# Four parts of a gated-attention kernel rearranged: f32r products and an early load in the token stage, written-out loops, local inputs made ready ahead, and a new order in the early windows

## Chip, cores and metric

One core of a Trainium2 chip runs the whole kernel in one launch. The metric is device time in microseconds (us), the median of several runs. The engines are TensorE (PE), VectorE (DVE), ScalarE (ACT), GpSimd (POOL) and SyncE (SP); SP issues nearly all DMAs.

## What is computed

The input x has 4 sequences of 1024 tokens with 256 features. With xn its layernorm, the result is x + s · silu(f):

```python
xn = layernorm(x)
q, k, v = split(xn @ w_qkv.T, 3)                   # 16 heads of 16
s = softmax(rope(q) @ rope(k).T / 4) @ v @ w_out.T # global, over 1024 tokens
for l in range(2):                                 # f, from xn
    q, k, v = split(shift_token(xn) @ wqkv[l], 3)  # 8 heads of 64
    q, k = rotary_xpos(l2norm(q) * q_scale[l], l2norm(k) * k_scale[l])
    xn = xn + local_attention(q, k, v) @ wo[l]     # windows of 128 tokens and the one before
    xn = xn + gated_gelu_ffn(layernorm(shift_token(xn)))
```

## The kernel before

The program is three blocks that run one after the other; inside a block each engine has its own list of instructions and they meet at semaphores. An "f32r" product takes a value split into a high and a low part and makes three products of 32-bit operands (high·high, high·low, low·high) in place of the f32 product, which appears as two records per operand pair.

**Token preparation** (`prepare_tokens`). Four batches of 8 tiles of 128 tokens, two half batches c of 512 columns in each batch. DVE normalises x (L183 to L195), PE transposes it (L285), ACT copies it to `xs` (L252) and POOL copies `xs` on to `xnt` (L150), the residual that the local layers read. For each tile PE projects q and k, 512 columns wide (L296), and v, 256 wide (L299), as f32 products; DVE makes the rotary terms (L208 to L210), POOL adds them (L162), PE turns them (L307), ACT takes the high part (L269) and DVE the low part (L216). SP stores q, k (L105) and v (L109) for each half batch. On PE a tile's projection is followed by the transposes of the tile before it; the transposes of the next half batch stand behind tile 2 and those of the next batch behind tile 7.

**Global attention** (`global_attention`). 32 stacks of two heads, in 8 iterations of 4. For a stack, PE makes scores for row maxima (L549) and DVE reduces them (L669, joined at L678); the maxima go by DMA into rows of the stack's query tensor (L437). Then PE makes the transposed scores (L576), ACT the exponentials (L737) and PE the products with v (L592). The maxima of one stack are made while the scores of the one before it run. At the start SP loads four stacks (8 DMAs each, L419 to L428), then v (L431), then copies raw weights of the local layers (L820, L821), then places the first row maxima (L437). DVE fills rows of ones in the key tensors (L710), reduces all maxima of stack 0 and half of stack 1's. The body of an iteration is written out on PE; on DVE and ACT iterations 1 to 6 are a hardware loop, as they are on SP and POOL.

**Local layers** (`local_layers`). Groups g of four windows w, W = 4g + w; each window passes through stages in different steps. In the first two groups (W 0 to 7) the feed-forward part has no work yet, and there the global output is finished: DVE inverts the softmax sums (L1658) and divides the output by them (`divide`, L1654), PE projects it (`project_o`, L1283) and ACT copies the result out (`take_s`, L1497). SP loads output and inverse sums of chunk c once `divide` of chunk c − 1 is done (L1415, L1417). The order in such a window before the change:

```python
# PE:  project q, k | turn_probs, project v, values | turn_qk | scores(W, 0) | project_o(W-1) | scores(W, 1)
# DVE: rotate | divide(W-1) | [take_next] | mask_and_max 0, 1 | normalise 0, 1
# ACT: ... | take_s(W-1) | exponentials(W)
```

Before its first window, DVE splits the first chunk of the input into high and low (`take_h`, L1625 and L1628), and scales two tables of rotary factors: the one of layer 0 there and the one of layer 1 in group 2 (`scale_tables`, L1875). SP loads the tables and the scales at the block's start (L1397, L1400).

## Time and profile before

| | us |
|---|---|
| median of 3 runs | 2303.22 (2302.21 to 2305.33) |
| the profiled execution | 2310.06 |
| its span | 2308.3 |
| PE busy in the span | 2197.8 (95%) |
| DVE busy | 1620.2 (70%) |
| ACT busy | 1375.1 (60%) |
| POOL busy | 614.2 (27%) |

The times of instructions come from the profiled execution and count from the start of its span. Ends of matmuls are modelled, so lengths of neighbours on PE overlap, and start-to-start distances say more than busy lengths. In a timeline a row gives start, length, engine, line, operation, tiles and shapes, the number of neighbouring instructions put into one row, and in brackets how long the engine had been idle and what released it. "PEclk" is the granted clock as a share of 2.4 GHz.

### The profile page before, as it was taken

Reading aid. Unit: us, or ns where it says so; the run is one execution under the profiler, and the core shown is the slowest. Engines: PE = TensorE matmul, PEld = TensorE weight load, DVE = VectorE, ACT = ScalarE, POOL = GpSimd, SP = SyncE. Lnnn points to the kernel's source line nnn. Section 1 sums busy time; section 2 is a strip of 40 time slices with the busy share of each in tenths; the row PEclk is TensorE's granted clock in tenths of the full one; section 3 lists DMA queues with packets and bytes.
Section 4 is the critical chain, followed back from the end, with each engine's and each line's share of the span. In section 5 each row is a group of like instructions: output and inputs, shape, how many; then the busy total and the mean of one; then the engine's idle time right before and its main releaser. Section 6 shows DMA issues by size and latency. Waiting matters only on the chain.

```text
span 2308.3 us, 43409 instructions
## 1 busy us (share of the span) xinstructions
PE 2197.8 (95%) x14592; PEld 1287.6 (56%) x14592; DVE 1620.2 (70%) x3785; ACT 1375.1 (60%) x2547; POOL 614.2 (27%) x493
## 2 busy tenths in 40 slices
PE   7869999999999987989999999999999999999998
PEld 4533333334333335656766766756766766766755
DVE  5767999999999936666566665656666665655635
ACT  2214888888888864645655645645655645655633
POOL 4521300000000005423333333323333233333302
PEclk9975999999999998999999999999999999999999
DMA  4575111122211112210000000000010000000122
GB/s 139 181 236 173 57 57 57 56 66 66 66 47 57 43 63 94 95 37 1 1 0 0 0 0 0 27 1 1 9 37 1 1 0 0 0 0 0 55 92 73
DMA packets 76984, 108.96 MB, mean 47 GB/s; under 512 B 14204, under 2 KB 49360, under 8 KB 76752
## 3 DMA queue, kind: packets, MB, share of 16 engines
q1 hardware_dynamic: 76864, 107.30, 14.6%
q8 instruction: 82, 1.34, 0.2%
q14 instruction: 38, 0.31, 0.0%
HBM read 68.74 MB, written 43.95 MB: 49 GB/s over the span
## 4 chain that ended last, share of the span: by engine, by line
PE 51%; DVE 2%; issue 1%; ACT 1%; DVEq 0%; ACTq 0%
PE ffn L1199 24%; PE l_ps_o L1157 5%; PE ring L1145 5%; PE ring L1185 4%; PE ps_v L1132 3%; PE ps_q L1132 3%; PE ps_k L1132 2%; PE ring L1169 2%; PE ring L1187 1%; DVE l_probs L1675 1%; PE ring L1188 0%; ACT k_ring L1481 0%; DVE l_probs L1687 0%; ACT l_probs L1489 0%; PE ps_k L1221 0%
## 5 line engine op out<-in xcount | busy, mean ns | idle before, releaser
L669 DVE TENSOR_REDUCE maxima<-ps_m 128x1 f32<-128x512 f32 x1024 | 629.7, 683 | 30.7 <-PE ps_m L549 26.7
L737 ACT ACTIVATE probs<-ps_st 128x1024 f32<-128x1024 f32 x512 | 521.0, 1025 | 172.0 <-PE ps_st L576 152.8
L549 PE MATMUL ps_m<-k_st,q_st 48*128 48x512 f32 x1024 | 398.2, 472 | 19.8 <-DMA k_st<-ks 15.6
L576 PE MATMUL ps_st<-q_st,k_st 50*128 50x512 f32 x1024 | 373.3, 450 | 2.3 <-DMA q_st<-max_rows 1.9
L1489 ACT ACTIVATE l_probs<-l_probs,l_neg_max 128x256 f32<-128x256 f32 x512 | 254.0, 498 | 194.8 <-DVE l_neg_max L1675 194.8
L592 PE MATMUL ps_o<-probs,v_st 128*32 128x256 f32 x4096 | 327.4, 398 | 0.1
L1675 DVE CUSTOM_DVE_ANT_1 l_probs<-ring,l_mask 128x256 f32<-128x256 f32 x384 | 140.1, 421 | 198.5 <-PE ring L1185 198.0
L576 PEld LDWEIGHTS ps_st<-q_st,k_st 50*128 50x128 f32 x1024 | 157.2, 189 | 198.4 <-issue 176.5
L1468 ACT COPY p_turned<-ring 128x512 f32<-128x512 f32 x256 | 140.4, 599 | 163.7 <-PE ring L1145 163.5
L1094 POOL TENSOR_SCALAR clipped<-sumsq 128x16 f32<-128x16 f32 x64 | 16.1, 252 | 765.7 <-DVE sumsq L1642 765.7
L549 PEld LDWEIGHTS ps_m<-k_st,q_st 48*128 48x128 f32 x1024 | 169.4, 193 | 53.0 <-DVE maxima L669 31.3
L1096 POOL TENSOR_TENSOR inv_norm<-clipped,halves 128x16 f32<-128x16 f32 x64 | 187.5, 2930 | 5.3
L592 PEld LDWEIGHTS ps_o<-probs,v_st 128*32 128x32 f32 x4096 | 84.7, 109 | 172.9 <-ACT probs L737 110.3
L1758 DVE SCALAR_TENSOR_TENSOR hidden<-ffn,b_l,gate 128x512 f32<-128x512 f32 x96 | 71.9, 749 | 145.2 <-PE ffn L1199 70.8
L1199 PE MATMUL ffn<-hidden,w_l 128*128 128x512 f32 x384 | 172.9, 600 | 0.0
L1687 DVE TENSOR_SCALAR l_probs<-l_probs,l_inv_total 128x256 f32<-128x256 f32 x512 | 166.2, 388 | 4.5
L1098 POOL TENSOR_TENSOR rope_a<-rope_a,rope_b 128x1024 f32<-128x1024 f32 x64 | 156.9, 2452 | 0.0
L1145 PE MATMUL ring<-l_ident,l_probs 128*128 128x128 f32 x1024 | 142.6, 280 | 13.6 <-DVE l_probs L1687 13.6
L1157 PE MATMUL l_ps_o<-p_turned,v_ring 128*64 128x128 f32 x2048 | 149.2, 283 | 5.2 <-ACT p_turned L1468 5.2
L508 POOL TENSOR_TENSOR max_hl<-row_max,zeros 128x16 fp32r<-128x16 f32 x32 | 7.1, 221 | 542.3 <-DVE row_max L678 542.3
L1157 PEld LDWEIGHTS l_ps_o<-p_turned,v_ring 128*64 128x64 f32 x2048 | 109.9, 138 | 66.0 <-issue 53.4
L1104 POOL TENSOR_TENSOR qk_n<-rope_a,inv_norm 128x1024 f32<-128x1024 f32 x64 | 123.1, 1924 | 84.4 <-PE ring L1169 74.1
(192 smaller groups left out, 3879.7 us busy)
## 6 DMA issues: line engine op xcount, KB each, us to landing
qs<-split SPq DMA_DIRECT2D x16, 512.0 KB, 3.5
ks<-split SPq DMA_DIRECT2D x16, 512.0 KB, 5.1
q_st<-qs SPq DMA_DIRECT2D x64, 128.0 KB, 2.5
k_st<-ks SPq DMA_DIRECT2D x64, 128.0 KB, 3.2
o<-o_sb SPq DMA_DIRECT2D x32, 256.0 KB, 2.4
hidden<-o SPq DMA_DIRECT2D x17, 256.0 KB, 6.5
x_in<-in_L_attn_x_dram SPq DMA_DIRECT2D x8, 512.0 KB, 5.6
v<-v_sb SPq DMA_DIRECT2D x16, 256.0 KB, 4.7
```

The costliest lines, as they stand in the source:

```text
L549: nc.tensor.matmul(bank(base, use)[:, :], q_st[u][r, qt * P:(qt + 1) * P], k_st[u][r, h * CH:(h + 1) * CH], start=True, stop=True).then_in ...
L576: mm = nc.tensor.matmul(ps_st[j][:, h * CH:(h + 1) * CH], k_st[u][r, kt * P:(kt + 1) * P], q_st[u][r, h * CH:(h + 1) * CH], start=True, st ...
L592: mm = nc.tensor.matmul(ps_o[r:r + 32, q], v_st[:, kt, 2 * u + j, :], probs[:, kt % 4, j, h * CH + q.start:h * CH + q.stop], start=(kt == ...
L669: nc.vector.tensor_reduce(maxima[:, par, side(e), tile + e // 4, e % 2:e % 2 + 1], bank(base, k + e)[:, :], AX_X, ALU.max).then_inc(m_used, 1)
L737: nc.scalar.activation(probs[:, kt % 4, j, :], ps_st[j][:, :], ACT.Exp, scale=float(G_DIM) ** -0.5).then_inc(exp_done, 1)
L1096: nc.gpsimd.tensor_tensor(inv_norm[:, :], clipped[:, :], halves[:, :], ALU.pow).then_inc(inv_done, 1)
L1132: mm = nc.tensor.matmul(bank[:, :], h[a][:, k, w * P:(w + 1) * P], wt.wqkv[b][:, k, n * INNER:(n + 1) * INNER], start=(e == 0), stop=(e == ...
L1145: mm = nc.tensor.transpose(ring[(PT + p) % 2][:, (2 * j + s) * P:(2 * j + s + 1) * P], probs[:, 2 * p + j, s * P:(s + 1) * P], wt.ident[:, :])
L1157: mm = nc.tensor.matmul(ps_o[j * HDIM:(j + 1) * HDIM, p * P:(p + 1) * P], v_ring[:, slot, head * HDIM:(head + 1) * HDIM], p_turned[:, p % ...
L1199: mm = nc.tensor.matmul(ffn[bank][:, :], a, b, start=(n == 0), stop=(n == len(operands) - 1))
L1489: nc.scalar.activation(probs[:, head, :], probs[:, head, :], ACT.Exp, bias=neg_max[:, head:head + 1], scale=-1.0, accum_out=total[:, head: ...
L1687: ins = nc.vector.tensor_scalar(probs[:, head, :], probs[:, head, :], inv_total[:, head:head + 1], None, ALU.mult)
```

## The change

1. **Token preparation.** The weights are split into two f32r parts kept in buffers of the local layers (ACT the high one, DVE the low one); PE waits for both before its first transposes. The projection becomes six f32r products for q and k and six for v per tile. ACT makes four copies of a half batch (to `xnt` and to the high part of `xs`) in place of two; DVE makes the low part of `xs` (`x_low`, two instructions per half batch); POOL no longer copies to `xnt`. The next batch's transposes stand behind tile 6. SP stores v ahead of q and k.
2. **First stack.** Its eight loads are issued in the first stage, and the rows of ones are set by POOL, whole key tensors at once; for stacks 1 to 3 POOL first waits for all stores.
3. **Loops.** The hardware loops of DVE and ACT in global attention are written out.
4. **Start of the local layers** (`Start`). SP loads tables and scales behind the first iteration of global attention; DVE scales both tables and splits the first input at the end of its list there, into the tensors of stack 0.
5. **Early windows.** `project_o` stands behind both halves of the scores, `divide` behind both `mask_and_max`, `take_s` behind the exponentials.

```diff
@@ -39,7 +39,45 @@
...
+class Stacks:
...
+    def set_ones(self, pool, u):
+        self.nc.gpsimd.memset(self.k[u][:, :].bitcast(F32), -1.0).then_inc(self.ones, 1)
+
+    def load(self, sp, i, u, first=False):
+        qs_dram, ks_dram = self.dram
+        for j in range(2):
+            head, at = 2 * u + j, self.BLOCK * j
+            src = qs_dram[bass.ds(i, 1), head, :, :, :].rearrange("o d s n -> (o d s) n")
+            sp.dma_start(self.q[u][at:at + self.PAIRS, :].bitcast(F32), src).then_inc(self.arrived[u], 16)
+            if first:
+
+                sp.wait_ge(self.ones, u + 1)
+            src = ks_dram[bass.ds(i, 1), head, :, 0, :].rearrange("o d n -> (o d) n")
+            sp.dma_start(self.k[u][at:at + self.PAIRS, :].bitcast(F32),
+                         src.unsqueeze(1).broadcast_to([G_DIM, 2, L])).then_inc(self.arrived[u], 16)
+            for dst, dram, s in ((self.q, qs_dram, 0), (self.k, ks_dram, 1)):
+                src = dram[bass.ds(i, 1), head, :, s, :].rearrange("o d n -> (o d) n")
+                sp.dma_start(dst[u][at + self.PAIRS:at + self.TERMS, :].bitcast(F32), src).then_inc(self.arrived[u], 16)
+
@@ -48,6 +86,9 @@
...
+
+
+        w_parts = [w[:, :, 0:3 * D] for w in wt.wqkv]
@@ -55,7 +96,7 @@
...
-        xs = sb("xs", [P, 2, KD, CH])
+        xs = [sb("xs_high", [P, 2, KD, CH], F32R), wt.w1[0][:, :, 0:2 * CH].rearrange("p k (c n) -> p c k n", c=2)]
@@ -98,15 +144,15 @@
...
+                    sp.wait_ge(v_copied, 8 * i + 4 * c + 4)
+                    for f in range(KD):
+                        dst = v_dram[bass.ds(2 * i + f, 1), c * 4:c * 4 + 4, :, :].rearrange("o t p n -> p (o t) n")
+                        sp.dma_start(dst, v_sb[:, c, :, f * P:(f + 1) * P]).then_inc(stored[c], 16)
                     sp.wait_ge(low_done, 8 * i + 4 * c + 4)
                     for part, dram in ((0, qs_dram), (1, ks_dram)):
                         for f in range(KD):
                             dst = dram[bass.ds(2 * i + f, 1), :, :, :, c * CH:(c + 1) * CH].rearrange("o h d s n -> (o h d) s n")
                             sp.dma_start(dst, split[:, c, 2 * part + f, :, :].bitcast(F32)).then_inc(stored[c], 16)
-                    sp.wait_ge(v_copied, 8 * i + 4 * c + 4)
-                    for f in range(KD):
-                        dst = v_dram[bass.ds(2 * i + f, 1), c * 4:c * 4 + 4, :, :].rearrange("o t p n -> p (o t) n")
-                        sp.dma_start(dst, v_sb[:, c, :, f * P:(f + 1) * P]).then_inc(stored[c], 16)
@@ -124,6 +170,10 @@
...
+                for c in range(2):
+
+                    sp.wait_ge(stored[c], 16 * STORES)
+                stacks.load(sp, 0, 0, True)
@@ -144,15 +194,12 @@
...
-                        pool.wait_ge(xs_done, 4 * i + 2 * c + 2)
-                        apart(pool, pool_passed)
-                        for k in range(KD):
-                            nc.gpsimd.tensor_copy(xnt[:, k, bass.ds(2 * i + c, 1), 1:].rearrange("p o n -> p (o n)"),
-                                                  xs[:, c, k, :]).then_inc(xnt_done, 1)
                         if c == 0:
 
+                            pool.wait_ge(xnt_done, 4 * i + 2)
+                            apart(pool, pool_passed)
                             nc.gpsimd.tensor_copy(xnt[:, :, bass.ds(2 * i + 1, 1), 0:1].rearrange("p k o n -> p k (o n)"),
-                                                  xs[:, 0, :, CH - 1:]).then_inc(xnt_done, 1)
+                                                  xnt[:, :, bass.ds(2 * i, 1), CH:].rearrange("p k o n -> p k (o n)")).then_inc(edge_done, 1)
@@ -170,6 +217,7 @@
...
                     wt.clear(nc)
+                stacks.set_ones(pool, 0)
@@ -216,8 +264,20 @@
...
+                def x_low(i, c):
+                    for k in range(KD):
+                        dve.wait_ge(xs_high, 4 * i + 2 * c + k + 1)
+                        src = xnt[:, k, bass.ds(2 * i + c, 1), 1:].rearrange("p o n -> p (o n)")
+                        nc.vector.tensor_tensor(xs[1][:, c, k, :], src, xs[0][:, c, k, :], ALU.subtract).then_inc(xs_done, 1)
+
                 def body(i, first, last):
+                    if first:
+                        x_low(i, 0)
                     for t in range(TILES):
+                        if t == 3:
+                            x_low(i, 1)
+                        if t == TILES - 1 and not last:
+                            x_low(i + 1, 0)
                         rotate(i, t, first)
@@ -235,6 +295,9 @@
...
                 dve.wait_ge(consts_in, 48)
+                for k in range(KD):
+                    dve.wait_ge(w_high, k + 1)
+                    nc.vector.tensor_tensor(w_parts[1][:, k, :], wqkv[:, k, :], w_parts[0][:, k, :], ALU.subtract).then_inc(w_low, 1)
@@ -245,11 +308,11 @@
                 def take_x(i, c, first):
                     if not first:
 
-                        act.wait_ge(xnt_done, 5 * i + 2 * c - 2)
                         act.wait_ge(v_mm, 8 * i + 4 * c - 4)
                     act.wait_ge(x_turned, 2 * (2 * i + c) + 2)
                     for k in range(KD):
-                        nc.scalar.copy(xs[:, c, k, :], ps_x[k][:, :]).then_inc(xs_done, 1)
+                        nc.scalar.copy(xnt[:, k, bass.ds(2 * i + c, 1), 1:].rearrange("p o n -> p (o n)"), ps_x[k][:, :]).then_inc(xnt_done, 1)
+                        nc.scalar.copy(xs[0][:, c, k, :], ps_x[k][:, :]).then_inc(xs_high, 1)
 
@@ -263,12 +326,15 @@
...
-                        if t == TILES - 1 and not last:
+                        if t == TILES - 2 and not last:
                             take_x(i + 1, 0, False)
...
+                act.wait_ge(consts_in, 48)
+                for k in range(KD):
+                    nc.scalar.copy(w_parts[0][:, k, :], wqkv[:, k, :]).then_inc(w_high, 1)
@@ -292,11 +358,11 @@
...
-                    for k in range(KD):
-                        mm = nc.tensor.matmul(ps_qk[t % 2][:, :], xs[:, c, k, s], wqkv[:, k, 0:2 * D], start=(k == 0), stop=(k == KD - 1))
+                    for n, (k, a, b) in enumerate(TERMS3):
+                        mm = nc.tensor.matmul(ps_qk[t % 2][:, :], xs[a][:, c, k, s], w_parts[b][:, k, 0:2 * D], start=(n == 0), stop=(n == len(TERMS3) - 1))
                     mm.then_inc(qk_mm, 1)
-                    for k in range(KD):
-                        mm = nc.tensor.matmul(ps_v[t % 2][:, 0:D], xs[:, c, k, s], wqkv[:, k, 2 * D:], start=(k == 0), stop=(k == KD - 1))
+                    for n, (k, a, b) in enumerate(TERMS3):
+                        mm = nc.tensor.matmul(ps_v[t % 2][:, 0:D], xs[a][:, c, k, s], w_parts[b][:, k, 2 * D:], start=(n == 0), stop=(n == len(TERMS3) - 1))
@@ -314,7 +380,7 @@
...
                             turn_x(i, 1, first)
-                        if t == TILES - 1 and not last:
+                        if t == TILES - 2 and not last:
@@ -324,13 +390,14 @@
...
                 pe.wait_ge(consts_in, 48)
+                pe.wait_ge(w_low, KD)
@@ -460,17 +509,16 @@
...
                 for c in range(2):
 
                     sp.wait_ge(stored[c], 16 * STORES * (B - 1))
-                for u in range(NB):
-                    load(0, u, True)
-                    if u == 0:
-                        sp.dma_start(ident[:, :], ident_in).then_inc(ident_loaded, 16)
+                sp.dma_start(ident[:, :], ident_in).then_inc(ident_loaded, 16)
+                for u in range(1, NB):
+                    stacks.load(sp, 0, u, True)
                 for c in range(2):
@@ -486,12 +534,18 @@
...
                 wt.load_w1(sp, 0)
                 body(0, True, False)
+                st.load(sp)
...
             def _(pool):
+                for c in range(2):
+
+                    pool.wait_ge(stored[c], 16 * STORES * B)
+                for u in range(1, NB):
+                    stacks.set_ones(pool, u)
@@ -705,17 +759,18 @@
...
-                for u in range(NB):
-                    for j in range(2):
-                        nc.vector.memset(k_st[u][BLOCK * j + PAIRS:BLOCK * (j + 1), :].bitcast(F32), -1.0).then_inc(k_ones, 1)
                 take_maxima(0, 0, 0, 0, range(2 * HALF))
                 join_maxima(0, 0, 2 * HALF)
                 take_rows(0, 2 * HALF, 0, 0)
                 take_maxima(0, USES, 1, 0, range(HALF))
                 body(0, False)
-                with dve.Fori(1, ITERS - 1) as i:
+                for i in range(1, ITERS - 1):
                     body(i, False)
                 body(ITERS - 1, True)
+                for l in range(DEPTH):
+                    st.scale_tables(dve, l)
+                dve.wait_ge(st_ready, 2 * TILES * (UNITS - NB + 1))
+                st.take_h(dve, 0, 0)
 
@@ -748,7 +803,7 @@
...
-                with act.Fori(1, ITERS - 1) as i:
+                for i in range(1, ITERS - 1):
@@ -888,7 +943,53 @@
...
+class Start:
...
+        self.h = [rows.rearrange("p (k n) -> p k n", k=KD) for rows in (stacks.q[0], stacks.k[0])]
...
+    def load(self, sp):
+        for l in range(DEPTH):
+            sp.dma_start(self.wt.tables[l][:, :, :, :], self.xpos.rearrange("(t p) s n -> p t s n", p=P)).then_inc(self.tables_in[l], 16)
+        for s, scale in enumerate(self.scale_rows):
+            sp.dma_start(self.scales[:, :, s, :], scale.unsqueeze(0).broadcast_to([P, DEPTH, HDIM])).then_inc(self.scales_in, 16)
+
+    def take_h(self, dve, g, n):
...
+    def scale_tables(self, dve, l):
+
+        half = HDIM // 2
+        dve.wait_ge(self.scales_in, 16 * 2)
+        dve.wait_ge(self.tables_in[l], 16)
...
+        ins.then_inc(self.tables_done, 1)
@@ -1345,8 +1440,6 @@
...
                             scores(W, w, 0)
-                        if not forward and W:
-                            project_o(W - 1)
@@ -1370,6 +1463,8 @@
...
                         if mid_:
                             scores(W, w, 1)
+                        if not forward and W:
+                            project_o(W - 1)
@@ -1394,11 +1489,6 @@
...
 
-                load_tables = lambda l: sp.dma_start(tables[l][:, :, :, :], xpos.rearrange("(t p) s n -> p t s n", p=P)).then_inc(tables_in[l], 16)
-                load_tables(0)
-                for s, scale in enumerate((q_scale, k_scale)):
-                    sp.dma_start(scales[:, :, s, :], scale.unsqueeze(0).broadcast_to([P, DEPTH, HDIM])).then_inc(scales_in, 16)
@@ -1578,10 +1668,10 @@
...
                             nc.scalar.preload_act_table_set(EXP_LN)
+                        if mid_:
+                            exponentials(W)
                         if not forward and W:
                             take_s(W - 1)
-                        if mid_:
-                            exponentials(W)
                         if not forward and W == CHUNKS - 1:
@@ -1795,8 +1879,6 @@
...
                             invert()
-                        if not forward and W:
-                            divide(W - 1)
@@ -1823,6 +1905,9 @@
...
                             mask_and_max(g, w, 0)
                             mask_and_max(g, w, 1)
+                        if not forward and W:
+                            divide(W - 1)
+                        if mid_:
                             normalise(W, 0)
@@ -1856,27 +1941,13 @@
...
-                        scale_tables(0 if name == "wqkv" else 1)
...
-
-                take_h(0, 0)
+                dve.wait_ge(st.tables_done, DEPTH)
                 dve.wait_ge(cleared, CLEARED)
```

## Rows read from the trace of the kernel before

**Rows 1.** Windows: length; busy us (instructions) of PE, PEld, DVE, ACT, POOL; clock; DMA share, GB/s.

```profile
0.00:144.50 144.50, 112.40 (x448) 70.57 (x448) 89.36 (x224) 36.94 (x81) 62.35 (x81) 0.96 0.51 177
144.50:853.70 709.20, 691.65 (x6176) 275.66 (x6176) 643.16 (x1096) 539.83 (x544) 51.81 (x139) 0.94 0.24 71
853.70:1001.00 147.30, 120.98 (x696) 80.93 (x696) 94.77 (x252) 74.42 (x197) 63.88 (x38) 0.91 0.30 105
```

**Rows 2.** Timeline of PE, one tile of token preparation: start, length.

```profile
128.29 1.88 PE L296 MATMUL ps_qk<-a_wqkv,xs 128*128 128x512 f32 x4
130.01 1.03 PE L299 MATMUL ps_v<-a_wqkv,xs 128*128 128x256 f32 x4
```

**Rows 3.** Waits of PE in token preparation: us in total, times, longest.

```profile
PE ps_qk L296 <- ACT xs L252: 7.3, 4, 2.1
```

**Rows 4.** Timeline of DVE: row maxima of two stacks.

```profile
354.51 0.18 DVE L678 TENSOR_REDUCE row_max<-maxima 128x16 f32<-128x32 f32 x1
...
374.87 0.18 DVE L678 TENSOR_REDUCE row_max<-maxima 128x16 f32<-128x32 f32 x1
```

**Rows 5.** Timeline of PE: output projections of early windows 6 and 7.

```profile
967.04 3.71 PE L1283 MATMUL ffn<-mid,dev 128*128 128x512 f32 x8
...
994.25 6.08 PE L1283 MATMUL ffn<-mid,dev 128*128 128x512 f32 x8 [5.72 <-DVE mid L1654]
```

**Rows 6.** Timeline of PE: two f32r products of window 7.

```profile
973.25 0.40 PE L1132 MATMUL ps_k<-wqkv_high,h_high 128*128 128x512 f32 x1
973.48 0.40 PE L1132 MATMUL ps_k<-wqkv_low,h_high 128*128 128x512 f32 x1
```

**Rows 7.** Timeline of DVE: split of the local input, first and second time.

```profile
853.80 1.55 DVE L1625 CAST h_high<-xnt 128x512 fp32r<-128x512 f32 x2 [27.17 <-PEq L410]
855.27 1.27 DVE L1628 TENSOR_TENSOR h_low<-xnt,h_high 128x512 fp32r<-128x512 f32 x2
...
982.43 3.44 DVE L1628 TENSOR_TENSOR h_low<-xnt,h_high 128x512 fp32r<-128x512 f32 x2
```

**Rows 8.** Timeline of all engines at the start.

```profile
12.81 1.51 DVE L195 TENSOR_SCALAR xn<-x_in,moments,rstd 128x256 f32<-128x256 f32 x4 [0.31 <-POOL rstd L143]
...
14.63 1.07 ACT L252 COPY xs<-ps_x 128x512 f32<-128x512 f32 x2 [12.61 <-PE ps_x L285]
```

**Rows 9.** Timeline of SP's DMA issues, from stage one into stage two.

```profile
141.50 2.62 SPq L109 DMA_DIRECT2D v<-v_sb  x2
...
164.65 0.59 SPq L820 DMA_DIRECT2D wqkv_raw<-in_L_ffn_wqkv_dram  x1
...
174.87 1.57 SPq L437 DMA_DIRECT2D q_st<-max_rows  x2
```

**Rows 10.** Timeline of DVE: first reductions of global attention.

```profile
154.02 19.21 DVE L669 TENSOR_REDUCE maxima<-ps_m 128x1 f32<-128x512 f32 x32
```

**Rows 11.** Timeline of PE: first scores of stack 0.

```profile
185.91 0.79 PE L576 MATMUL ps_st<-q_st,k_st 50*128 50x512 f32 x1 [1.92 <-DMA q_st<-max_rows]
```

**Rows 12.** Windows of stack 0 and stack 1 (columns as in rows 1).

```profile
185.90:223.10 37.20, 37.15 (x203) 13.40 (x203) 23.31 (x38) 18.21 (x18) 5.35 (x4) 0.50 0.52 152
223.10:243.50 20.40, 20.40 (x197) 8.45 (x193) 19.46 (x34) 16.53 (x17) 5.37 (x4) 0.97 0.11 34
```

**Rows 13.** Timeline of DVE: scaling of the two tables.

```profile
861.11 2.64 DVE L1875 TENSOR_TENSOR tables<-tables,scales 128x512 f32<-128x512 f32 x6 [4.56 <-DMA scales<-in_L_ffn_k_scale_dram]
...
1027.46 2.63 DVE L1875 TENSOR_TENSOR tables<-tables,scales 128x512 f32<-128x512 f32 x6
```

**Rows 14.** Timeline of PE: first product of the local layers.

```profile
856.69 0.77 PE L1132 MATMUL ps_q<-wqkv_high,h_high 128*128 128x512 f32 x1 [4.35 <-DVE h_low L1628]
```

**Rows 15.** Timeline of DVE: end of a maximum (window 6), a divide (window 7).

```profile
968.65 0.08 DVE L1675 DVE_READ_ACCUMULATOR2_ANT l_neg_max<- 128x1 f32 x1
...
980.62 1.22 DVE L1654 TENSOR_TENSOR mid<-hidden 128x1024 f32<-128x1024 f32 x1
```

**Rows 16.** Page, part 6, DMA issues: KB each, median us to landing.

```profile
hidden<-o SPq DMA_DIRECT2D x17, 256.0 KB, 6.5
```

107 lines of the change are left out of this document (54 added, 53 removed).

## The prediction

> **What bounds the kernel now.** I read the stages first, then the order inside each. The windows of [rows 1] split the span: token preparation (to 144.5 us) with PE at 112.40 of 144.50 us; global attention (to 853.7) with PE and DVE both near full; the first eight local windows (to 1001) with PE at 120.98 of 147.30. The remaining 1,307 us are touched at one place only. In the first stage PE paces a tile: the query-key products of one take 1.72 us (start to start, [rows 2]), and at batch starts PE waits for ScalarE's copies of the turned input, 7.3 us in all [rows 3]. In global attention one stack follows another every 20.36 us [rows 4], set by the loop of scores on PE and exponentials on ScalarE; only the entry is slow. In the early local windows PE holds the end, broken by a wait for DVE [rows 5].
>
> The profiled execution took 2310.06 us, 1.8 around its span of 2308.3, and lies 6.8 above the median 2303.22. No row says where these 6.8 lie, so I sum differences against the profiled one and take them off the median. About 0.2%, 4.6 us, is what a measurement of this kernel can tell from no change.
>
> **First stage.** Four f32 records become six f32r products. The local layers' f32r products of 512 columns start 0.23 us apart [rows 6]: six make 1.40, so 0.32 saved in each of 32 tiles, 10.2 us. For 256 columns no row exists: six lie between 0.70 (half the price by width) and 1.40 (no cheaper than 512), against 1.03 of the four records [rows 2]. I take about 0.8, nearest to the price by width, and count no gain; at 1.40 the stage would lose what the wide ones give.
>
> Against that stand sixteen new DVE subtractions of 512 columns (low half of the input), both inputs in SBUF. The like one of the local layers took 0.63 (1.27 for two) alone and 1.72 (3.44 for two) where GpSimd was at work [rows 7]. I take 0.63 to about 1, and they sit behind four ScalarE copies, 2.1 us by the 1.07 of two [rows 8], instead of two. Moving the next batch's transposes one tile up covers most of it at batch starts; at the half batch nothing covers it. In DVE's order I get the fifth tile of a batch 0.5 later, the next batch's first 1.5 to 2 earlier than a steady tile would give, and 9.4 us by the last tile. GpSimd loses its input copies, which it had time for.
>
> The first projection comes later. DVE must subtract two weight halves of 768 columns (0.95 each, by width from 0.63) after its normalised input, which ends at 14.32 [rows 8]; PE waits for both ahead of its first transposes, which now start at 16.2 rather than 12.65. Transposes, four copies and the subtraction then bring the first product from 15.7 (end of the two copies, [rows 8]) to about 20.1: +4.4. ScalarE's weight copies run while DVE normalises. Net gain of the stage **5.0**, bounds 0 and 10.
>
> **Boundary.** SP now sends v while the last low halves are awaited; before, its two v issues of 2.62 us [rows 9] came last and held the block's end. Gain **2.6**.
>
> Stack 0's eight loads leave the boundary and DVE's memsets go to GpSimd, so DVE's 32 first reductions, which started at 154.02 and took 19.21 [rows 10], could start some 8 us sooner. That is not what stack 0 waits for: its first scores start at 185.91, released by the DMA of the row maxima [rows 11], 11 us after that DMA's issue at 174.87; I read it as queued behind the raw weight copies issued from 164.65 [rows 9]. Those come after all stack loads, so only SP's shorter list moves it. 32 loads from 144.5 to 164.2 are 0.6 each; eight fewer would be 4.9. But loads of stacks 1 to 3 now also wait for GpSimd's whole-tile memset, itself behind the landing of the last stores (about 2.3). Gain **2.6**, bounds 0 (the raw copies end as late as before) and 7.7 (the reductions set it).
>
> **Clock.** From 185.90 to 223.10, all of stack 0, the granted clock was 0.50 (1.2 GHz) with PE busy 37.15 of 37.20 us; the next stack took 20.40 at 0.97 [rows 12]. So 16.8 us lie there. The change shortens PE's idle time ahead of the maxima, but the maxima are paced by DVE, so PE still has gaps in them. I count no gain; to either side it could be a whole 16.8.
> The Trainium skill ("TensorE: Matmul & The Clock Gate", Part 1) says that the default state is throttled and activity releases it. This row disagrees for 37 us; by that rule stack 0 would run warm and the sum be lower by these 16.8.
>
> **Unrolled loops.** The row maxima of stacks 8 and 9 (354.51, 374.87) lie 20.36 apart, across the branch of DVE's and ScalarE's loops [rows 4]; the stack from 223.10, within written-out code, took 20.40 [rows 12]. Branches cost nothing that shows: **0**.
>
> **Tables and first input of the local layers.** The two scalings (2.64 and 2.63, [rows 13]) and the split of the first input go to DVE's end of global attention; DVE stood idle for 27.17 before the split [rows 7], which hides them. Their loads go on SP behind the first iteration's, where nothing is short of them. At the local start the first product (856.69, after 4.35 waiting for the low half, [rows 14]) can start at the block's start: −2.8. DVE's 4.56 wait for the scales and 2.64 of work before the first rotation [rows 13] go, at most 7.2. The second half of window 1's scores no longer stands behind the first output projection: 1.1. So between 3.9 and 8.3; I take the middle, **6.1**. In group 2 the second scaling stood between the softmax and the normalisation that PE's next transposes await: **2.6**.
>
> **Reordered early windows.** Before, the output projection (967.04, 3.71 us) ran between the two halves of the scores and covered DVE's maxima of the first, which end at 968.73 [rows 5, 15]. Now the second half waits there with nothing in between: 967.04 to 968.75, 1.7 us in each of windows 2 to 6: **+8.5**. Behind PE's wait stand the next window's products, so it is paid in full; the projection later has its operand ready.
>
> The divide moves behind both maxima, about 7.1 us later in the window: to 968.73 plus some 2.6 for the second scores and maxima, 971.3, where a period of 16.4 before 980.62 had it at 964.2. It frees the buffer of the next output loads, so these start later too. Only window 7 feels it: its projection is last and already waits 5.72 for DVE [rows 5]. After divide(6) (980.62 + 1.22, [rows 15]) some 1.9 of issues and 6.5 of landing [rows 16] left about 2.6 of slack until divide(7), and 7.1 − 2.6 is **+4.5**. Bounds for the whole reorder: +6 (half of the waits absorbed by DVE's earlier maxima) and +15. ScalarE's copies move behind the exponentials, which nothing waits for.
>
> **Sum.** In the order above: −5.0 − 2.6 − 2.6 − 6.1 − 2.6 + 8.5 + 4.5 = −5.9: 2303.2 − 5.9 = **2297.3**.
>
> **Rivals.**
> (a) The first stage gains nothing, 0.18: 256 columns cost 1.40, or the subtractions cost 1.72 beside GpSimd's rotary sums. For it: 3.44 against 1.27 in [rows 7]; against it: the subtraction stands where GpSimd has just finished a tile. The sum loses its 5.0: 2302.3, no change.
> The Trainium skill ("SBUF — State Buffer", "Who interferes with whom") says that a DVE instruction with two SBUF inputs contends with a GpSimd instruction that reads SBUF; that speaks for (a), and the 3.44 agrees.
> (b) The reorder costs more than the start gives back, 0.17, slower. Place: the second scores of windows 2 to 7. If the waits are paid in full and also cool the clock, as in other stretches where PE idles, it costs 15; if the start gains only 3.9, the local part is +8.5. That decides once the two earlier stages give less than 8.5; with the first at nil (5.2 left) it is 2306.5, with another cold stretch about 2310.
> (c) Stack 0 runs warm earlier, 0.10: −16.8 on the sum, 2280.5. For it: PE's gap before the maxima shrinks by half. Against it: 37 us fully busy at 0.50 did not end it.
> (d) The clock stays low for one stack longer, 0.05: 2314.
> (e) The early load moves nothing since the row maxima still land behind the raw copies, 0.05: 2300.
>
> **How the numbers follow.** The forecast holds 0.45; its own range, 2290 to 2302, has about three quarters below 2298.6 (faster by over 0.2%). With (c) and half of (e), faster 0.46; same: a quarter of the forecast, (a), the rest of (e): 0.32; slower: (b) and (d): 0.22. The range from 2285 to 2310 leaves out (c), (d) and little else.
>
> **What would show it.** The first product at about 20, the first scores of the second stage some 10 us earlier than 185.91, at clock 0.50 for about 37 us; stacks 20.4 apart as before; no table scaling after 853; in windows 2 to 6 a wait of 1.7 us ahead of the second half of the scores, released by DVE's maxima; the last early projection waiting longer than 5.72. It is wrong if batches do not shorten, if stack 0 takes other than 37 us, or if these waits are not there.

## The result, and the profile after

The changed kernel takes 2329.44 us (2326.23 to 2331.80, 4 runs) against 2304.27 (4 runs) for the kernel before: ratio 1.0109, 95% interval 1.0093 to 1.0125, slower by 25 us. Its profiled execution has a span of 2324.2, 15.9 longer than that of before (2308.3). The rest of the 25 lies in the choice of executions: before's profiled one took 2310.06, 5.8 above its median, and the changed kernel's was the fastest of its four, 3.2 below its median. The forecast was 2297.3, in a range from 2285 to 2310.

Windows of the changed kernel by stage (columns as in rows 1):

```profile
0.00:137.50 137.50, 96.53 (x576) 82.15 (x576) 101.83 (x242) 45.89 (x99) 54.12 (x66) 0.99 0.58 190
137.50:837.70 700.20, 685.25 (x6176) 273.55 (x6176) 642.52 (x1104) 539.36 (x544) 54.43 (x142) 0.96 0.25 74
837.70:1020.10 182.40, 135.18 (x696) 86.14 (x696) 85.70 (x242) 76.05 (x197) 62.50 (x38) 0.81 0.21 73
```

Against [rows 1] the first stage is 7.0 us shorter (137.50 for 144.50) and the second 9.0 (700.20 for 709.20), but the early windows take 182.40 instead of 147.30. The same 696 instructions keep PE busy for 135.18 instead of 120.98, and the mean clock is 0.81 instead of 0.91.

| milestone | before | after | change since the row above |
|---|---|---|---|
| global attention starts | 144.5 | 137.5 | −7.0 |
| first scores of stack 0 [rows 11] | 185.91 | 176.26 | −2.65 |
| row maxima of stack 2 | 232.31 | 216.25 | −6.4 |
| row maxima of stack 31 | 821.76 | 805.77 | +0.1 |
| first product of the local layers [rows 14] | 856.69 | 838.07 | −2.6 |
| first product of group 2 | 1001.05 | 1020.16 | +37.7 |
| end of the span | 2308.3 | 2324.2 | −3.2 |

Most of these go the way that was forecast. Two do not. The 6.4 up to the row maxima of stack 2, where no gain was counted, is scatter between executions: in e1 below, with the same code up to there, it is 0.7. The other is the early windows, 37.7 longer. Timeline of PE in window 3 of the changed kernel, the answer to [rows 5]:

```profile
900.22 1.14 PE L1280 MATMUL ring<-k_ring,q_t 64*128 64x256 f32 x8 [0.82 <-ACT k_ring L1571]
903.12 2.08 PE L1280 MATMUL ring<-k_ring,q_t 64*128 64x256 f32 x8 [1.76 <-DVE l_neg_max L1759]
908.00 5.96 PE L1378 MATMUL ffn<-mid,dev 128*128 128x512 f32 x8 [2.81 <-DVE mid L1738]
913.40 0.79 PE L1227 MATMUL ps_q<-wqkv_high,q_st 128*128 128x512 f32 x1
```

and of DVE in the same window:

```profile
902.88 0.08 DVE L1759 DVE_READ_ACCUMULATOR2_ANT l_neg_max<- 128x1 f32 x1
905.34 0.42 DVE L1759 CUSTOM_DVE_ANT_1 l_probs<-ring,l_mask 128x256 f32<-128x256 f32 x1 [2.37 <-PE ring L1280]
...
906.73 1.22 DVE L1738 TENSOR_TENSOR mid<-hidden 128x1024 f32<-128x1024 f32 x1
```

Between the two halves of the scores PE waits 1.76 for DVE's first maxima, as foreseen (it was 0, with the projection in between). Then the projection waits 2.81 more, for the divide, which stands behind the second maxima (906.73, ending at 907.95). And its eight records take 5.96 instead of 3.71, the second half of the scores 2.08 instead of 1.13. The windows of these stretches (columns as in rows 1) say why; the granted clock is the third number from the end:

```profile
898.00:903.00 5.00, 2.54 (x24) 1.75 (x20) 3.91 (x13) 2.33 (x6) 5.00 (x2) 0.93 0.00 0
903.00:908.00 5.00, 2.08 (x8) 1.27 (x8) 2.66 (x10) 3.24 (x13) 1.92 (x2) 0.50 0.00 0
908.00:914.00 6.00, 6.00 (x9) 2.69 (x10) 2.54 (x11) 0.82 (x3) 0.00 (x0) 0.62 0.37 129
914.00:917.00 3.00, 3.00 (x16) 2.42 (x15) 0.69 (x1) 1.39 (x3) 0.00 (x0) 1.00 0.71 267
```

From 903 to 908, with PE busy 2.08 of 5 us, it is 0.50 (1.2 GHz) throughout. So the level falls here within the first wait, and in windows 6 and 7 too, where the second scores also take 2.08; in windows 2 and 4 they still take 1.14, and only the projection behind the second wait is slow (6.16 and 6.55). PE's waits over the whole phase (us in total, times, longest):

```profile
PE ffn L1378 <- DVE mid L1738: 23.3, 8, 3.6
PE ring L1280 <- DVE l_neg_max L1759: 8.9, 5, 1.8
PE ring L1282 <- DVE l_neg_max L1759: 3.8, 2, 2.1
```

and those of the kernel before:

```profile
PE ffn L1283 <- DVE mid L1654: 11.9, 2, 6.2
...
PE ring L1185 <- DVE l_neg_max L1675: 0.5, 2, 0.3
```

Seven waits for the maxima are 12.7 us together; those for the divide are 23.3 in 8. Before, there were two of 11.9 together for the divide, and 0.5 for maxima.

The other steps, in rows. The first product of the first stage and two of 256 columns (timeline of PE), then groups of the stage, with busy us, mean ns and waits:

```profile
21.70 0.80 PE L362 MATMUL ps_qk<-wqkv_high,xs_high 128*128 128x512 f32 x1 [2.87 <-DVE w_high L271]
...
26.84 0.28 PE L365 MATMUL ps_v<-wqkv_high,xs_high 128*128 128x256 f32 x1
26.96 0.29 PE L365 MATMUL ps_v<-wqkv_low,xs_high 128*128 128x256 f32 x1
```

```profile
L362 PE MATMUL ps_qk<-wqkv_high,xs_high 128*128 128x512 f32 x64 | 28.3, 443 | 9.9 <-DVE w_high L271 9.9
...
L271 DVE TENSOR_TENSOR w_high<-xnt,xs_high 128x512 fp32r<-128x512 f32 x16 | 11.7, 762 | 5.5 <-ACT xs_high L315 5.5
...
L300 DVE TENSOR_TENSOR wqkv_low<-a_wqkv,wqkv_high 128x768 fp32r<-128x768 f32 x2 | 1.8, 942 | 0.0
```

256 columns cost 0.12 us from start to start, half of 512: six are 0.72. The sixteen subtractions take 0.76 each, the weights' 0.94. PE's waits behind them (L362, 9.9 us in 8) replace the 7.3 of [rows 3]. Its waits for GpSimd's rotary sums, ahead of the transposes of q and k, grow from 4.2 (7 times) to 8.6 (17 times), so part of what PE gained is spent there.

### The profile page after: what moved, and what is told of

Same layout as the page of the kernel before. It is cut to its first block, busy times and chain, and to the rows that moved or that the text cites. A ratio compares the mean times of both kernels' runs of the same rounds, so it can differ in the third digit from the quotient of the medians.

```text
span 2324.2 us, 42463 instructions
## 1 busy us (share of the span) xinstructions
PE 2188.1 (94%) x14720; PEld 1300.9 (56%) x14720; DVE 1619.7 (70%) x3795; ACT 1385.0 (60%) x2565; POOL 607.3 (26%) x481
## 4 chain that ended last, share of the span: by engine, by line
PE 53%; DVE 2%; issue 2%; ACT 1%; DMA 0%; SPq 0%; DVEq 0%; ACTq 0%
PE ffn L1294 25%; PE l_ps_o L1252 5%; PE ring L1240 5%; PE ring L1280 4%; PE ps_v L1227 3%; PE ps_q L1227 3%; PE ps_k L1227 3%; PE ring L1264 2%; DVE l_probs L1759 1%; PE ring L1282 1%; PE ffn L1378 1%; PE ring L1283 0%; ACT k_ring L1571 0%; DVE l_probs L1771 0%; DMA hidden<-inv 0%
```

## The experiments

They ran in four groups, each on a chip of its own beside runs of the kernel before, whose median was 2305.5 for e1 to e4, 2305.4 for e5 to e8, 2304.7 for e9 to e11 and 2302.4 for e12. Ratios are to these; a difference of runs from two groups also holds what the chips differ by. "New order" means part 5 of the change.

### Which part is the loss: e1 to e3

**e1**, the changed kernel without part 5 (all three engines in the old order):

```diff
                         if mid_:
                             scores(W, w, 0)
+                        if not forward and W:
+                            project_o(W - 1)
...
                             invert()
+                        if not forward and W:
+                            divide(W - 1)
...
```

> The changed kernel with the old order of the early windows on PE, DVE and ScalarE. Theory (the new order makes PE wait twice in each early window, 1.8 us for the first maxima and 2.8 us for the divide, and these waits also bring the 1.2 GHz level, together 7.7 us a window): the early phase, 181.7 us in the changed kernel, falls to about 141, and the time to 2283 to 2291, well below the kernel before. Rival (the early windows are slow because their input now lies in the stack tensors and everything starts earlier): the phase stays above 165 us and the time above 2310.

Measured: 2285.9 us, ratio to before 0.9897 (0.9864 to 0.9929). From the first local product to group 2 it is 142.0 us (843.64 to 985.63), against 182.1 in the changed kernel and 144.4 before. So parts 1 to 4 together gain some 20 us, and part 5 loses 43 (by the medians; 40.1 by the phase). PE's wait for the divide in this phase, and the phase as a window (columns as in rows 1):

```profile
PE ffn L1378 <- DVE mid L1738: 11.3, 2, 5.7
```

```profile
843.40:985.60 142.20, 118.64 (x696) 78.99 (x697) 89.08 (x242) 74.19 (x197) 63.30 (x38) 0.93 0.27 93
```

**e2**, the kernel before with only the new order, on all three engines:

```diff
                             scores(W, w, 0)
-                        if not forward and W:
-                            project_o(W - 1)
...
                             invert()
-                        if not forward and W:
-                            divide(W - 1)
...
```

> The kernel before with only the new order of the early windows. Theory: the whole loss, +34 to +42 us, about 2342, with the same two waits and the same 1.2 GHz stretches in windows 2 to 6. Rival (the price given in the prediction, one wait of 1.7 us a window and 4.5 at the end): +13, about 2317.

Measured: 2346.07, ratio 1.0180 (1.0141 to 1.0218), 40.6 above the kernel before; the phase takes 185.9, 41.5 more than before. The theory holds, the prediction's price of +13 falls. The waits are those of the changed kernel, on code in which nothing else was changed:

```profile
PE ffn L1283 <- DVE mid L1654: 23.5, 8, 3.9
PE ring L1185 <- DVE l_neg_max L1675: 8.9, 5, 1.8
...
PE ring L1187 <- DVE l_neg_max L1675: 3.4, 2, 1.7
```

**e3**, the changed kernel with only DVE's divide back in its old place:

```diff
                             invert()
+                        if not forward and W:
+                            divide(W - 1)
...
                             mask_and_max(g, w, 1)
-                        if not forward and W:
-                            divide(W - 1)
```

> The changed kernel with only the divide put back to its old place on DVE; PE keeps the projection behind both halves of the scores. Theory: the 2.8 us wait for the divide goes, the 1.8 us wait for the maxima stays. If the clock falls only for both waits together, windows take 16.4 + 1.7, the early phase about 150 and the time about 2298; if 1.8 us alone bring the 1.2 GHz level, about 2305 to 2310. Rival (the loss lies in the place of the projection on PE alone): no gain over the changed kernel, 2329.

Measured: 2299.86, ratio 0.9974 (0.9955 to 0.9992), some 30 us below the changed kernel. The wait for the divide is gone, that for the maxima stays. Timeline of PE in windows 3 and 4:

```profile
904.64 2.08 PE L1280 MATMUL ring<-k_ring,q_t 64*128 64x256 f32 x8 [3.88 <-DVE l_neg_max L1759]
906.65 5.57 PE L1378 MATMUL ffn<-mid,dev 128*128 128x512 f32 x8
...
925.00 1.13 PE L1280 MATMUL ring<-k_ring,q_t 64*128 64x256 f32 x8 [1.79 <-DVE l_neg_max L1759]
```

In window 4 a wait of 1.79 alone leaves PE fast (scores 1.13), and so in windows 2, 5 and 6; in the changed kernel the like wait let the level fall in three of seven, and why it does so in one window and not in another stays open. In window 3 DVE splits the next chunk's input ahead of its maxima (3.43 for the low half alone), the wait is 3.88, and scores and projection run at 1.2 GHz (2.08, 5.57). The phase takes 154.4, 12.4 more than in e1 and 27.7 less than in the changed kernel. So the wait for the maxima alone is the lesser part, and the divide's place is what makes the order dear. The divide cannot stay late while the projection goes back between the scores: it would wait for maxima of scores that stand behind it, so that was not tried.

### Waits or clock: e11

**e11**, the changed kernel with twelve products ahead of the projections of windows 1 to 7 (into `ffn[0]`, overwritten by the projection):

```diff
...
+                        for _ in range(filled):
+                            nc.tensor.matmul(ffn[0][:, :], wt.wqkv[0][:, 0, 0:P], wt.wqkv[0][:, 0, 0:CH], start=True, stop=True)
...
+                            project_o(W - 1, 12)
```

> The changed kernel with its new order of the early windows, and twelve products of 128 rows and 512 columns on PE ahead of each output projection of windows 1 to 7, in its wait for the divide; their results are overwritten. Theory (of the 7.7 us a window, 4.6 are the two waits and 3.1 the 1.2 GHz level behind them): the projection takes 3.7 again, a window about 21, and the time falls by about 15 to 20 from 2329.4, to 2310 to 2315. Rival (the level is not tied to the waits): the fillers run at 1.2 GHz, 5.1 us for the 2.8 of the wait, and the time rises to 2340.

Measured: 2320.68 (2308.74 to 2325.43, 10 runs), 9 below the changed kernel: between theory and rival. The runs fall into two groups, four near 2309 and five near 2324, with one between; the profiled one is of the upper group, and no row shows what the lower one does otherwise. Timeline of PE in window 3:

```profile
909.66 2.08 PE L1280 MATMUL ring<-k_ring,q_t 64*128 64x256 f32 x8 [1.76 <-DVE l_neg_max L1764]
911.67 5.03 PE L1375 MATMUL ffn<-wqkv_high 128*128 128x512 f32 x12
916.53 3.60 PE L1383 MATMUL ffn<-mid,dev 128*128 128x512 f32 x8
```

The projection is fast again, 3.60 here and at most 3.71 in the other six. But in this window the level falls already in the first wait, so the fillers start at 1.2 GHz, take 5.03 in a wait of 2.8, and give back much of what they save; over the seven windows they take 28.0, where the waits were 19.7. The phase is 173.4, 8.7 shorter. The split is better read from e1 and the changed kernel: PE's waits for DVE's divide and maxima grow by 24.7 us (23.3 + 8.9 + 3.8 − 11.3), and the same 696 instructions keep PE busy 16.5 us longer (135.18; 118.64 in e1). The sum, 41.2, is near the phase's 40.1; lengths on PE are modelled and overlap.

### The first stage, the start and the loops: e4, e7, e6, e10

**e4**, the kernel before with the changed `prepare_tokens` in it, but without the early load. Its `prepare_tokens` against that of the changed kernel:

```diff
-                stacks.load(sp, 0, 0, True)
...
-                stacks.set_ones(pool, 0)
```

> The kernel before with only the new first stage: split operands, four copies on ScalarE, low half on DVE, v stored first. The early load of the first stack is not in it. Theory (the prediction's step): global attention starts 7 us sooner than 144.5, and the time falls by as much, to 2297; first product at about 21 us. Rival (a) of the prediction: 256 columns cost as much as 512, or the subtractions take 1.7 us, and nothing is gained: 2304 or above.

Measured: 2302.4 (2294.63 to 2306.06, 12 runs), ratio 0.9976 (0.9958 to 0.9993). In its profile global attention starts 7.0 sooner and the first scores come at 179.39, 6.5 sooner; the median shows 3 of the 7 expected. The gain is there in the rows, but the median is no fit measure of it: the twelve runs lie up to 11 us apart (on this, see stack 0 below). Against e4, the early load in e1 brings the first scores from 179.39 to 176.15: 3.2.

**e7**, e1 with part 4 undone: loads of tables and scales, scaling and split in the local layers again (both tables are loaded ahead of the scales here, where the kernel before had the scales between).

```diff
-                st.load(sp)
...
-                    st.scale_tables(dve, l)
...
-                st.take_h(dve, 0, 0)
...
+                st.load(sp)
                 sp.dma_start(w_out[:, :].rearrange("p (k n) -> p k n", k=KD), w_out_t.rearrange("(k p) n -> p k n", p=P)).then_inc(w_out_in, 16)
...
+                        st.scale_tables(dve, 0 if name == "wqkv" else 1)
...
+                st.take_h(dve, 0, 0)
```

> The changed kernel with the old order of the early windows, and with tables, scales and first input loaded and made ready in the local layers again. Theory (the prediction's step, 6.1 at the start and 2.6 in group 2): from the last output copy of global attention to the first product of group 2 about 147 instead of 142, and 2.6 more behind it; time about 2294. Rival (the first windows are held by other waits): no difference, 2286.

Measured: 2296.43, ratio 0.9965 (0.9951 to 0.9979), 10.5 above e1. From the row maxima of stack 31 to group 2 it takes 183.1, against 174.3 in e1 and 179.3 before; from there to the end 1307.4, 1304.0 and 1307.3. So against the kernel before the start gives 5.0 and the second table 3.3. Against e7 itself it is 8.8 and 3.4; e7's order of loads makes DVE wait longer for the scales than before, 7.31 against 4.56 [rows 13]. The timeline of DVE in e7 shows this wait, which part 4 takes away:

```profile
845.88 2.64 DVE L983 TENSOR_TENSOR tables<-tables,scales 128x512 f32<-128x512 f32 x6 [7.31 <-DMA scales<-in_L_ffn_k_scale_dram]
```

**e6**, e1 with the hardware loops of DVE and ScalarE kept:

```diff
-                for i in range(1, ITERS - 1):
+                with dve.Fori(1, ITERS - 1) as i:
                     body(i, False)
```

> The changed kernel with the old order of the early windows, and the hardware loops of DVE and ScalarE in global attention kept. Theory: branches cost nothing, stacks follow one another every 20.36 us with and without, 2286. Rival (a taken branch stalls the instruction fetch): at the six branches some stacks are longer, by 0.5 us or more, and the time is 3 us or more above 2286.

Measured: 2320.83 (2306.41 to 2343.01, 9 runs), ratio 1.0078 (1.0050 to 1.0105): 35 us slower than e1, on a step that I had costed at nothing (20 of them in the profiled execution, which is the shortest of the nine; no row shows what lengthens the others further). The row maxima of stacks 8 and 9 lie 23.3 apart, and at the next four branches 26.3, 26.4, 22.2 and 23.7; from stack 2 on all others are at most 20.38. The five excesses are 20.1 together. Timeline of DVE at the first of these:

```profile
342.84 5.18 DVE L723 TENSOR_REDUCE maxima<-ps_m 128x1 f32<-128x512 f32 x8
350.28 2.48 DVE L723 TENSOR_REDUCE maxima<-ps_m 128x1 f32<-128x512 f32 x4 [2.26 <-issue]
```

DVE's first reductions behind the branch come after 2.26 us in which it waits for nothing that the profile shows ("issue"); at the last of the five branches this is 2.34, at the other three DVE's wait is put down to PE. The page's DMA part counts more instruction transfers, on queue 14, 63 for e6 and 38 for the kernel before. The changed kernel has 47 and no long stack, so the count by itself does not measure the stall:

```profile
q14 instruction: 63, 0.52, 0.1%
```

```profile
q14 instruction: 38, 0.31, 0.0%
```

**e10**, e6 with eight small memsets on DVE ahead of the loop, so that its code lies where the eight removed memsets had put it:

```diff
+                for n in range(8):
+                    nc.vector.memset(maxima[:, 1, 1, n, 0:1], 0.0)
                 take_maxima(0, 0, 0, 0, range(2 * HALF))
```

> e6 (loops kept) with eight small memsets of an unused column of DVE's own maxima tile ahead of the loop, which put DVE's loop back to where it stands in e4 (there the eight row-of-ones memsets stood ahead of it, and no stack was longer than 20.38). Theory (the stall of e6 depends on where the loop's code lies, that is on instruction fetch): no longer stacks at the branches, instruction transfers back from 63 to about 39, time about 2286. Rival (the stall comes from the tables and the input prepared behind the loop, or from the loads and fills): unchanged, about 2320.

Measured: 2289.16 (2283.20 to 2297.91, 6 runs). From stack 2 on, row maxima are again at most 20.38 apart, and the instruction transfers are back to 39:

```profile
q14 instruction: 39, 0.32, 0.0%
```

Eight instructions that do nothing gain 32 us by the medians and 21 by the profiled executions. The stall hangs on where the loop's code lies, and moving the memsets to GpSimd (part 2) had moved it. So part 3 gains nothing by itself and saves 20 to 35 us that part 2 would have cost. That the stall is a fetch of code is read from the transfers; where the code's pages end no row shows. The Trainium skill ("Runtime: NRT & Kernel Launch", "Instruction fetch mechanics") says that a taken branch whose target lies outside the two pages at hand waits for a fetch of the target; e6 and e10 agree with it, at 1.9 to 6.0 us a branch.

### Stack 0 and its clock: e5, e8, e9, e12

**e5**, e1 with the first rows placed ahead of the raw copies on SP:

```diff
-                wt.copy_raw(sp)
                 place_rows(0, 0)
+                wt.copy_raw(sp)
```

> The changed kernel with the old order of the early windows, and the first row maxima placed ahead of the raw weight copies on SP. Theory (stack 0's start waits for the row maxima behind the raw copies): the first scores move from 176.2 to 171 to 172, where the half of stack 1's maxima ahead of them ends, and the time falls by about 4.5 from 2285.9, to 2281. Rival (the 14 us from issue to scores are the row DMA's own): first scores stay at 176.

Measured: 2288.29 (2287.26 to 2290.38). The first scores move to 172.23, so it was the queue behind the raw copies that held them. But no time is gained: in this run the row maxima of stack 2 come 47.0 us behind the first scores, in e1 45.7. (e1 ran in another group, with nearly the same median before.)

That distance is not fixed. It is 46.4 before, 40.0 in the changed kernel, 37.3 in e2 (which has before's first two stages), 39.2 in e10 and 37.4 in e7 (on PE both are e1 up to there). It hangs on when the granted clock rises: at 224 before, 38 us behind the first scores; at 199 in the changed kernel, 23 behind; at 202 in e2 and 193 in e7, 16 behind. PE is busy on the same pattern ahead of it each time. So on the same code (before and e2) the rise came 22 us later in one execution than in the other, and the row maxima 9 later. This fits the spread between runs: in e4 the mean clock is 0.978 in the shortest run and 0.972 in the longest. But how much of the spread is stack 0 is not shown, since only one execution of a kernel has rows. Windows of stacks 0 and 1 in the changed kernel, the answer to [rows 12]:

```profile
176.20:207.40 31.20, 31.10 (x203) 11.84 (x203) 22.95 (x38) 18.18 (x18) 5.35 (x4) 0.63 0.56 169
207.40:227.80 20.40, 20.32 (x195) 8.12 (x197) 19.87 (x35) 16.89 (x18) 5.38 (x4) 1.00 0.19 54
```

**e8**, e1 with twelve products of 128 rows in PE's wait ahead of the first scores:

```diff
+                for _ in range(12):
+                    nc.tensor.matmul(ps_st[0][:, 0:CH], k_st[0][:, 0:P], k_st[0][:, 0:CH], start=True, stop=True)
                 body(0, True, False)
```

> The changed kernel with the old order of the early windows, and twelve products of 128 rows and 512 columns on PE ahead of the first scores, in its wait for the row maxima; their results are overwritten. Theory (what ends the 1.2 GHz stretch of stack 0 is not PE's being busy): first scores at 176 still, stack 0 cold for 20 us or more, 2286. Rival (PE's idle time just before, or the 50 of 128 rows in use, keep the clock down): the clock is at 2.4 GHz when stack 0 starts, row maxima of stack 2 some 10 us earlier, 2276.

Measured: 2278.76 (2277.73 to 2284.64, 4 runs), ratio 0.9894 (0.9869 to 0.9919). The rival holds. The windows of the fillers, of stack 0 and of stack 1:

```profile
172.00:177.10 5.10, 5.10 (x13) 3.78 (x12) 1.04 (x2) 0.00 (x0) 0.00 (x0) 0.54 0.74 187
177.10:198.80 21.70, 21.36 (x186) 8.68 (x185) 21.00 (x37) 17.15 (x17) 5.28 (x4) 1.00 0.77 231
198.80:219.00 20.20, 20.11 (x195) 8.07 (x193) 19.68 (x35) 16.74 (x17) 5.49 (x5) 1.00 0.20 53
```

Stack 0 runs at 2.4 GHz from its first scores. In the kernel before PE was busy for 37 us on these scores, 50 rows high, and the stretch did not end [rows 12]; here it ends with the twelve products of full height. Whether their height or the idle time that they fill does it was not separated. e5 speaks against the idle time: there PE goes from the maxima straight into the first scores, and the clock is 0.50 from 172 to 210. Nor are the fillers needed for the rise as such, since e2 reached 2.4 GHz in the same scores without them, 16 us in; they bring it ahead of the scores.

**e9**, e5 with eleven such products ahead of the first turn of the maxima and one behind each of the next sixteen maxima:

```diff
+                for _ in range(11):
+                    fill()
                 turn_maxima(0, 0, 2 * HALF)
...
                     maxima_scores(0, USES + n, 1, n // 4, side(n), n % 2)
+                    fill()
```

> The changed kernel with the old order of the early windows and the row maxima ahead of the raw weight copies (as in e5), and with products of 128 rows filling PE: eleven ahead of the first turn of the maxima, where PE waits 4.8 us for GpSimd, and one behind each of stack 1's first sixteen maxima. Theory (full products ahead of stack 0 bring the 2.4 GHz level, as in e8): the clock is up by 164 to 168, holds while PE is kept busy, first scores at 172 and stack 0 in 20 us; row maxima of stack 2 at about 204 instead of 208.8 in e8, 2274. Rival (the level falls again in the maxima, paced by DVE): stack 0 cold as in e5, 2288, or later by the fillers, 2290.

Measured: 2292.01 (2286.37 to 2303.32). The clock rises, then falls again in the maxima, and the fillers delay the first scores to 184.06. Windows ahead of the turn, behind it, and in the maxima:

```profile
156.70:162.40 5.70, 5.08 (x12) 3.47 (x11) 1.22 (x3) 0.00 (x0) 2.33 (x10) 0.55 0.50 85
162.40:165.00 2.60, 2.53 (x7) 1.19 (x7) 1.73 (x4) 0.00 (x0) 0.02 (x1) 1.00 0.01 3
165.00:183.90 18.90, 18.90 (x27) 7.44 (x27) 9.38 (x14) 0.00 (x0) 0.00 (x0) 0.51 0.93 315
```

In the last PE is busy 18.90 of 18.90 us and the clock still 0.51. The rival holds, and stack 0 starts at 0.50.

**e12**, the edits of e5 and e8 together:

> e8 (old order of the early windows, twelve products of 128 rows ahead of the first scores) with the row maxima placed ahead of the raw weight copies as in e5: a version meant to beat both kernels. Theory: the fillers, not the row DMA, now stand directly ahead of the first scores, at 177 as in e8, with no idle time between; stack 0 warm in every run, row maxima of stack 2 at 208 to 209, time 2278 with a spread under 5 us. Rival (e8's warm stack 0 was one of the runs in which the clock rises early anyway): row maxima of stack 2 anywhere from 214 to 222, and a spread of 8 us or more around 2286.

Measured: 2288.79 (2287.10 to 2302.22, 9 runs), 10 above e8. The row maxima of stack 2 come at 218.30 and the spread is 15, as the rival had it, but not for its reason. Stack 0 is warm, but then PE stands still for stack 1's rows (timeline, then the window around it):

```profile
204.45 0.79 PE L630 MATMUL ps_st<-q_st,k_st 50*128 50x512 f32 x1 [8.65 <-DMA q_st<-max_rows]
```

```profile
200.00:210.00 10.00, 5.55 (x38) 2.37 (x39) 2.70 (x5) 2.57 (x3) 4.68 (x2) 0.55 0.97 231
```

Their DMA stands on SP behind the wait for the raw copies, which now start 8 us later (163.87; 155.55 in e8), and behind the weights loaded from them. The clock falls with it, to 0.55 in this window. With a cold stack 0 (e5) the wait is 0.36. e8 is the best version seen: some 25 us below the kernel before and 50 below the changed one.

## Why the prediction was wrong, point by point

**The step that failed** is "Reordered early windows", costed at +8.5 and +4.5. It lengthens the phase by 41.5 us on the kernel before (e2). In the changed kernel against e1 it is 12.7 of waits for the maxima where 8.5 stood, 12.0 more of waits for the divide where 4.5 stood, and 16.5 of slower clock where nothing stood. Three things in it were wrong.

- "The projection later has its operand ready": it has not. Part 5 moves the divide behind the second maxima, and these need the second scores, which now stand directly ahead of the projection. I followed the divide's effect on the next loads and not on its nearest reader. Behind the second scores stand 1.46 of maxima and 1.22 of divide, 2.8 us with the hand-overs, in every window (2.7 to 2.9; e3 takes just this away).
- The wait of 1.7 for the first maxima was right in size (1.76), but stands in seven windows, not five.
- The clock was left out of the likeliest case. PE, idle twice within 7 us, falls to 1.2 GHz in each of these windows, in some at the first wait and in some at the second; 16.5 us in all. Rival (b) named this, and priced it far too low: 15 for what costs 40.

The point on window 7, for which the 4.5 stood, did not come true: the last projection waits 3.6, not longer than 5.72, since the projection ahead of it now comes later too. The divide's cost arose in every window instead.

**What held.** First stage and store order: −7.6 in the sum, −7.0 in the rows. Its parts held less well than the total. By the prediction's own rows the first product follows 1.98 of transposes, 2.14 of copies and 0.63 of subtraction behind 16.2, at 20.95 and not at 20.1; it came at 21.70, 5.95 later than before where 4.4 was counted. On the other side, the four narrow f32 products take 0.87 from start to start (1.03 is the length), so the six of 0.72 gain 0.15 a tile, 4.8 us that were not counted. Early load: −2.6 in the sum, −2.65 in the rows; e5 confirms what held stack 0. The start: −6.1, measured −5.0. The second table: −2.6, measured −3.3. Rival (a) fell: 256 columns cost half of 512. The Trainium skill's rule on a DVE instruction with two SBUF inputs ("SBUF — State Buffer", "Who interferes with whom") spoke for (a); the subtractions took 0.76 on average, near the 0.63 of [rows 7], so here it cost little. (That 0.63 was not quite "alone": GpSimd ran memsets then, from 853.76.)

**Unrolling: 0 in the rows, but for a reason that I had wrong.** The kernel before had no stall at its branches, and I took that as the price of branches. It was luck of position: without part 3 the change would have lost another 20 to 35 us (e6).

**Clock.** I counted no gain and held 16.8 either way. The changed kernel's profile shows −6.4, by the run and not by the change (0.7 in e1, on the same code up to there).

So the forecast sum of −5.9 consisted of −18.9 of gains, which e1 bears out (−19.6 in the medians), and +13.0 for the reorder, which was +43.5 (+40.6 in e2).

## What to carry to other kernels

When an instruction is moved, follow the chain from its own inputs to its nearest reader first, engine by engine; what it frees for later comes second. A gap on PE costs more than its length where it lets the clock fall: here 24.7 us of added waits brought 16.5 us of slower work. A loop that shows no stall at its branch is no price for branches: here eight instructions fewer ahead of it brought one, and the written-out code had none.

## What was not expected of the hardware

- Eight instructions more or fewer ahead of a loop changed the kernel's time by 32 us in the medians and 21 in the profiled executions (e6, e10), by stalls at its branches.
- PE fully busy for 37 us stayed at 1.2 GHz [rows 12]; twelve products of full height brought 2.4 GHz, and it then held through the same work (e8). In e9 18.9 fully busy us of mixed products did not.
- On the same code, the clock rose 16 us behind the first scores of stack 0 in one execution (e2) and 38 in another (before). This moved what follows by 9 us.
